# A decoder layer's last attention group: one query job, two output products and the tile order of the tail moved

### What is the reference?

```python
x = layernorm(x + state_space_scan(x))                   # 512 tokens x 512 columns
q = rms_norm(x @ Wq)                                     # 32 heads of 128, 8 key/value heads
k, v = rms_norm(kv @ Wk), kv @ Wv                        # kv = context and x, 768 rows for each batch
x = layernorm(x + softmax(q k^T / sqrt(128)) v @ Wo)
logits = x @ W_gate + b_gate                             # 8 experts, two chosen for each token
y_all = relu(x @ W_e + b_e)
x = layernorm(x + mean of the two chosen experts' y_all)
```

### Which lines change?

In the last group the fourth query job goes from slot 4 to slot 10 and its sum of squares from slot 5 to slot 11, on all engines. TensorE sums tile 0 of the last group's output products for heads 0 and 1 in slots 12 and 14. In the tail, tiles 0 and 1 are summed over all heads before tiles 2 and 3. VectorE adds the first two biases of the first expert ahead of the routing. `w_piece` and its waits, below, are not changed.

```diff
@@ -26,6 +26,8 @@
 
 LAG = 6
 WO_AT = (6, 7, 8, 9)
+WO_LAST = (12, 14)
+Q_LAST, SS_LAST = {2: 2, 10: 3}, {3: 2, 11: 3}
 Q_NEXT, Q_THIS = {10: 0, 14: 1}, {2: 2, 4: 3}
 SS_NEXT, SS_THIS = {12: 0, 15: 1}, {3: 2, 5: 3}
 A_AT, B_AT = (5, 6, 7, 8), (11, 12, 14, 15)
@@ -484,8 +486,9 @@
                 cq_of((0, h))
 
             def slot(g, s, ph, first=False, final=False):
-                if s in SS_THIS:
-                    cq_of((g, SS_THIS[s]))
+                this = SS_LAST if final else SS_THIS
+                if s in this:
+                    cq_of((g, this[s]))
                 if s in SS_NEXT and not final:
                     cq_of((g + 1, SS_NEXT[s]))
                 for c, at in enumerate(A_FIRST if first else A_AT):
...
@@ -1028,12 +1035,12 @@
                 dve.tensor_tensor(oT[1][:, 3, part], PO[:, part], oT[0][:, 3, part], ALU.subtract).then_inc(S["o_lo"], 1)
 
             o_low_half(0)
-            wo_add(KVH - 1, 0, fbank[0])
+            wo_add(KVH - 1, 0)
             wo_add(KVH - 1, 1, fbank[1])
             dve.wait_ge(S["wo_add"], 4 * KVH - 2)
             stats(2)
+            o_low_half(1)
             apply_norm(2)
-            o_low_half(1)
             xT_low(2)
             wo_add(KVH - 1, 2, fbank[2])
             wo_add(KVH - 1, 3, fbank[3])
@@ -1042,6 +1049,16 @@
             apply_norm(3)
             xT_low(3)
 
+            def bias(ep, u, t, first=False):
+                J = 8 * ep + 4 * u + t
+                dve.wait_ge(S["f_mm"], J + 1)
+                if not (first and u == 0 and t < 2):
+                    dve.wait_ge(S["relu_done"], J - 1)
+                dve.tensor_tensor(zb[t % 2], fbank[t], be_s[:, 2 * ep + u, :], ALU.add).then_inc(S["z_done"], 1)
+
+            dve.wait_ge(S["ld_be"], 16)
+            bias(0, 0, 0, first=True)
+            bias(0, 0, 1, first=True)
             dve.wait_ge(S["const_ready"], 4 + NE)
             for t in range(TT):
                 dve.wait_ge(S["lg_mm"], TT)
@@ -1063,14 +1080,6 @@
                     .then_inc(S["lg_eq"], 1)
             dve.wait_ge(S["lg_eq"], 2 * TT)
             dve.tensor_tensor(wsel[:, :, :], wsel[:, :, :], wtmp[:, :, :], ALU.add).then_inc(S["lg_w"], 1)
-            dve.wait_ge(S["ld_be"], 16)
-
-            def bias(ep, u, t, first=False):
-                J = 8 * ep + 4 * u + t
-                dve.wait_ge(S["f_mm"], J + 1)
-                if not (first and u == 0 and t < 2):
-                    dve.wait_ge(S["relu_done"], J - 1)
-                dve.tensor_tensor(zb[t % 2], fbank[t], be_s[:, 2 * ep + u, :], ALU.add).then_inc(S["z_done"], 1)
 
             def gather(J, t):
                 dve.wait_ge(S["relu_done"], J + 1)
@@ -1078,7 +1087,8 @@
 
             for u in range(2):
                 for t in range(TT):
-                    bias(0, u, t, first=True)
+                    if u or t > 1:
+                        bias(0, u, t, first=True)
                     if u or t:
                         if 4 * u + t > 4:
                             dve.wait_ge(S["acc_done"], 4 * u + t - 4)
@@ -1269,6 +1279,8 @@
                 for h in heads:
                     if t == 0 and h == 0:
                         pe.wait_ge(S["b_split"], g + 1)
+                        pe.wait_ge(S["o_lo"], 4 * g + (2 if len(heads) > 1 else 1))
+                    if t == 0 and h == 1:
                         pe.wait_ge(S["o_lo"], 4 * g + 2)
                     if t == 0 and h == 2:
                         pe.wait_ge(S["o_lo"], 4 * g + 3)
@@ -1326,21 +1338,25 @@
                 if first and s == 2:
                     pe.wait_ge(S["ss_read"], 2)
                 ss = None
-                if s in SS_THIS:
-                    ss = (g, SS_THIS[s])
+                this = SS_LAST if final else SS_THIS
+                if s in this:
+                    ss = (g, this[s])
                 if s in SS_NEXT and not final:
                     ss = (g + 1, SS_NEXT[s])
                 scores(g, s, n, first, ph, ss)
                 if s in WO_AT and not first:
                     t = WO_AT.index(s)
                     if t == 0:
-                        pe.wait_ge(S["q_lo"], 4 * g + 4)
+                        pe.wait_ge(S["q_lo"], 4 * g + (3 if final else 4))
                     else:
                         pe.wait_ge(S["wo_add"], 4 * g - 4 + t)
                     wo_job(g - 1, t)
-                if s in Q_THIS and not (first and s == 2):
-                    pe.wait_ge(S["q_lo"], 4 * g + Q_THIS[s])
-                    q_job(g, Q_THIS[s])
+                job = Q_LAST if final else Q_THIS
+                if s in job and not (first and s == 2):
+                    pe.wait_ge(S["q_lo"], 4 * g + job[s])
+                    if final and job[s] == 3:
+                        pe.wait_ge(S["wo_add"], 4 * g)
+                    q_job(g, job[s])
                 if not final:
                     if s in Q_NEXT:
                         pe.wait_ge(S["q_lo"], 4 * g + 4 + Q_NEXT[s])
@@ -1351,6 +1367,10 @@
                     pe.wait_ge(S["q_lo"], 3)
                 if not (first and s < LAG):
                     values(g, s, first)
+                if final and s in WO_LAST:
+                    if s == WO_LAST[0]:
+                        pe.wait_ge(S["q_lo"], 4 * g + 4)
+                    wo_job(g, 0, heads=(WO_LAST.index(s),))
 
 
             keys(TT - 1)
@@ -1378,24 +1398,22 @@
             values(KVH, 0)
             values(KVH, 1)
             pe.wait_ge(S["exp_done"], END - 1)
-            for t in (0, 1):
-                wo_job(KVH - 1, t, fbank[t], (0, 1))
+            wo_job(KVH - 1, 1, fbank[1], (0, 1))
             values(KVH, 2)
             values(KVH, 3)
+            for t in (0, 1):
+                wo_job(KVH - 1, t, (PG, fbank[1])[t], (2,))
+            for t in (0, 1):
+                wo_job(KVH - 1, t, (PG, fbank[1])[t], (3,))
+            values(KVH, 4)
+            values(KVH, 5)
             pe.wait_ge(S["exp_done"], END)
             for t in (2, 3):
-                wo_job(KVH - 1, t, fbank[t], (0, 1))
-            for h in (2, 3):
-                for t in (0, 1):
-                    wo_job(KVH - 1, t, fbank[t], (h,))
-            values(KVH, 4)
-            values(KVH, 5)
-            for t in (2, 3):
-                wo_job(KVH - 1, t, fbank[t], (2,))
+                wo_job(KVH - 1, t, fbank[t], (0, 1, 2))
+            xT_transpose(2)
             pe.wait_ge(S["o_lo"], 4 * KVH + 1)
             for t in (2, 3):
                 wo_job(KVH - 1, t, fbank[t], (3,))
-            xT_transpose(2)
 
             def logits(b):
 
```

More of the change, by code:

```diff
@@ L715, in slot @@
                 act.wait_ge(S["negb_done"], n + 1)
-                if s in SS_THIS:
-                    act.wait_ge(S["ss_read"], 4 * g + SS_THIS[s] + 1)
+                this = SS_LAST if final else SS_THIS
+                if s in this:
+                    act.wait_ge(S["ss_read"], 4 * g + this[s] + 1)
                 if s in SS_NEXT and not final:
@@ L726, in slot @@
                     p_high(g, s, first)
-                if s + 1 in Q_THIS and not (first and s + 1 == 2):
-                    q_evac(g, Q_THIS[s + 1])
+                job = Q_LAST if final else Q_THIS
+                if s + 1 in job and not (first and s + 1 == 2):
+                    q_evac(g, job[s + 1])
                 if s + 1 in Q_NEXT and not final:
@@ L985, in slot @@
                     recip(n, s)
-                if s in SS_THIS:
-                    ss_evac(g, SS_THIS[s], ring(ph + s)[3])
+                this = SS_LAST if final else SS_THIS
+                if s in this:
+                    ss_evac(g, this[s], ring(ph + s)[3])
                 if s in SS_NEXT and not final:
@@ L1001, in slot @@
                     wo_add(g - 1, WO_AT.index(s + 1))
-                if s + 1 in Q_THIS and not (first and s + 1 == 2):
-                    q_low(g, Q_THIS[s + 1])
+                job = Q_LAST if final else Q_THIS
+                if s + 1 in job and not (first and s + 1 == 2):
+                    q_low(g, job[s + 1])
                 if s + 1 in Q_NEXT and not final:
```

### What did one profiled run look like?

One profiled execution on the slowest core, in us unless ns is written; L12 is line 12 of the kernel. 1 busy time (PEld: TensorE's weight loads), 2 busy tenths in 40 slices (PEclk: granted clock), 3 DMA queues, 4 the chain that ended last, 5 costly groups with the idle time before them and its releaser, 6 DMA issues.

```text
span 802.9 us, 14634 instructions
## 1 busy us (share of the span) xinstructions
PE 729.3 (91%) x5448; PEld 450.4 (56%) x5448; DVE 592.9 (74%) x997; ACT 473.5 (59%) x1054; POOL 394.8 (49%) x347
## 2 busy tenths in 40 slices
PE   5459878889998999999999999999999998889995
PEld 2136444455445666676766766766666666544442
DVE  4998999994246886776876876877867768357665
ACT  4874687665456775675775764865766757123221
POOL 2799999945205325315225423442352254057881
PEclk8699999999999999999999999999999999999998
DMA  7801652214345888797795885984985878612211
GB/s 232 356 1 28 159 102 34 45 28 131 53 96 172 145 179 159 124 175 142 139 166 120 173 160 107 185 164 92 191 156 111 168 160 159 144 53 68 95 47 52
DMA packets 246451, 101.83 MB, mean 127 GB/s; under 512 B 230048, under 2 KB 230112, under 8 KB 245488
## 3 DMA queue, kind: packets, MB, share of 16 engines
q1 hardware_dynamic: 244432, 100.76, 58.4%
q10 hardware_dynamic: 1952, 0.19, 0.2%
HBM read 43.18 MB, written 1.11 MB: 55 GB/s over the span
## 4 chain that ended last, share of the span: by engine, by line
PE 47%; DVE 30%; ACT 8%; issue 6%; POOL 5%; DMA 3%; SPq 1%; ACTq 0%; DVEq 0%; POOLq 0%
PE SR L1426 9%; PE POG L1278 9%; DVE mx L983 6%; PE POG L1319 6%; PE POG L1255 5%; DVE SR L870 5%; DVE RA L963 4%; PE SR L1293 4%; PE POG L1129 3%; DVE negb L994 2%; DVE RB L963 2%; PE SR L1129 2%; PE SR L1298 2%; POOL RB L400 2%; PE SR L1264 2%
## 5 line engine op out<-in xcount | busy, mean ns | idle before, releaser
L723 ACT ACTIVATE RB<-SR,negb,cq 128x768 f32<-128x768 f32 x128 | 126.9, 991 | 132.1 <-DVE negb L994 130.3
L481 POOL TENSOR_TENSOR cq<-ssq,half 128x4 f32<-128x4 f32 x32 | 33.3, 1039 | 228.8 <-DVE ssq L957 228.8
L419 POOL TENSOR_TENSOR RB<-RB 128x512 f16<-128x512 f32 x96 | 136.7, 1424 | 8.0
L983 DVE TENSOR_REDUCE mx<-SR 128x1 f32<-128x768 f32 x128 | 121.3, 948 | 0.0
L1319 PE MATMUL POG<-RA,RB 128*128 128x128 f16 x768 | 105.7, 219 | 0.0
L1293 PE MATMUL SR<-kTc,RA 128*128 128x512 f16 x384 | 104.4, 381 | 0.9 <-ACT RB L723 0.9
L1319 PE MATMUL POG<-RA,Vc_hi 128*128 128x128 f16 x1024 | 92.8, 220 | 8.6 <-DMA RA<-RB 2.9
L417 POOL TENSOR_SCALAR RB<-RB 128x512 f16<-128x512 f32 x96 | 65.2, 679 | 53.5 <-PE POG L1278 39.4
L1319 PEld LDWEIGHTS POG<-RA,Vc_hi 128*128 128x128 f16 x1024 | 72.7, 98 | 26.7 <-issue 7.3
L1426 PE MATMUL SR<-RB 128*128 128x512 f16 x384 | 83.5, 379 | 2.8 <-DVE RB L897 1.7
L1255 PE MATMUL POG<-RB 128*128 128x512 f16 x360 | 82.6, 379 | 0.0
(11 more groups left out here) (145 smaller groups left out, 1292.6 us busy)
## 6 DMA issues: line engine op xcount, KB each, us to landing
RB<-wa SPq DMA_DIRECT2D x48, 256.0 KB, 3.8
RB<-wb SPq DMA_DIRECT2D x48, 256.0 KB, 3.7
RB<-scratch SPq DMA_DIRECT2D x16, 512.0 KB, 6.0
kTc<-pieces SPq DMA_DIRECT2D x4, 1024.0 KB, 8.4
RA<-be SPq DMA_DIRECT2D x1, 2048.0 KB, 8.2
RB<-xT SPq DMA_DIRECT2D x4, 256.0 KB, 3.8
Vc_hi<-pieces SPq DMA_DIRECT2D x1, 1024.0 KB, 17.8
RB<-pieces SPq DMA_DIRECT2D x1, 1024.0 KB, 19.7
```

The costliest lines, as they stand in the source:

```text
L419: last = pool.tensor_tensor(w[1][:, c, :], f[:, c, :], w[0][:, c, :], ALU.subtract)
L723: act.activation(Pb[s % RING], ring(ph + s)[0], ACT.Exp, scale=cq[:, h, t:t + 1], bias=negb[:, s:s + 1], accum_out=lsum[:, s:s + 1]).then_ ...
L983: dve.reduce_max(mx[:, s:s + 1], ring(ph + s)[0], AX.X).then_inc(S["mx_done"], 1)
```

### What were the times without the change?

| | us |
|---|---|
| median of 3 runs | 804.32 (802.47 to 805.65) |
| profiled execution | 804.72 |
| its span in the trace | 802.9 |
| TensorE busy with matmuls | 729.3 (91%) |
| VectorE, ScalarE, GpSimd busy | 592.9, 473.5, 394.8 |
| mean granted TensorE clock | 0.976 of full speed |
| one `cq` on GpSimd (mean of 32) | 1.039 |
| sum of squares of one head on TensorE, in the chain at 644.38 | 0.79 |
| TensorE's wait ahead of the second expert's first tile, at 721.26 | 1.08 |

### What happened to the run time?

New time over old: 1.0097, so slower.

The changed kernel takes 812.15 us (median of 6 runs, 809.98 to 814.74) against 804.99 us of the kernel before in the same runs: ratio 1.0097, 95% interval 1.0081 to 1.0112, so 0.97% slower. The profiled spans are 809.9 and 802.9 us.

A forecast was written before the change was run, and what follows sets the result against it. It took TensorE to bound slots 6 to 9 of the last group, then VectorE and ScalarE, then a dependent tail. Terms +11.7 - 6.1 - 1.1 + 1.3 = +5.8 us gave 810.0 us, between 805.0 and 815.0.

The forecast's parts named there:

- Slots 6 to 10: Last group: with query job and sum of squares gone from slots 4 and 5, these slots come about 3.4 us earlier.
- Slot 13: Last group on TensorE: begins near 683.5 instead of 671.8, behind slot 12's product awaiting output-side pieces, +11.7 us.
- The two sets of pieces: GpSimd, last group: query-side pieces run from near 665.1 to about 673.6; after cq, the output-side set ends near 682.8.
- The clock: TensorE: twelve idle microseconds can lower its clock to 0.50, as an early idle stretch did, +1.3 us.
- The tail: Slot 13 to the first expert's matmuls: 26.5 us instead of 32.6 as waits shrink, -6.1 us.
- Biases ahead of the routing: Expert stage: adding biases ahead of routing returns the 1.1 us wait, -1.1 us.
- The strongest way to the other side: Pieces at 1.8 us, clock holds, tail at bare matmuls: about 802 us; faster by over 0.5% had chance 0.08.

### Why was the prediction right?

The prediction was 810.0 us, between 805 and 815, slower at 0.65; the kernel took 812.15 us against 804.99.

The main cause is a queue on GpSimd. GpSimd takes its work in the order of its program. Its query-side weight pieces may overwrite the old weights only when the last query job has read them; with that job moved from slot 4 to slot 10, GpSimd stands still for 23.66 us, and they start at 665.95 and not at 649.26. The fourth head's cq and the output-side pieces stand behind them in GpSimd's order, so these end at 683.43 and not at 673.47. The change also puts a product that reads the output-side pieces into TensorE's slot 12, where none was. TensorE's program has everything of slots 13 to 15 behind that product, so all of it waits too: 12.04 us idle. That this wait is the cost was shown from three sides. With the query job alone put back into slot 4 the wait was 1.59 us and the kernel took 803.9 us. With the job and the products left where the change put them and GpSimd's order altered (output-side pieces first, and the next load of query-side weights behind the tail's transposes) the wait was gone and the kernel took 800.2 us. With GpSimd's pieces left as late as the change made them and the products taken out of slots 12 and 14 it took 802.3 us.

Step by step:

- Slots 6 to 10 were to come 3.4 us earlier, as the job and its sum of squares leave slots that TensorE fills: measured 3.5 us (slot 3 to slot 10 took 25.63 us, 29.14 before).
- Slot 13 was to begin 11.7 us later: measured 12.3 us, from 15.8 us lost between slots 10 and 13 less those 3.5. The two sets of pieces took 8.5 and 8.0 us; the forecast had put in 8.5 and 8.2.
- The clock was forecast to fall to half speed in the wait and to cost 1.3 us. It fell: the granted clock was 0.50 from 676 to 684 and 0.55 from 684 to 688. The term was too small: the product, the scores and the value matmuls behind the wait took 1.24, 1.92 and 1.45 us, where the same work at full clock took 0.64, 0.98 and 1.00 us, 2.0 us in all. No row had priced it, and the early stretch that it was read from does not show an idle TensorE losing its clock. There the mean was 0.59 already from 12 to 16 us, with TensorE busy throughout and idle only from 16.3 on:

```profile
12.00:16.00 4.00, 4.00 (x13) 2.92 (x11) 3.93 (x8) 2.98 (x6) 1.40 (x2) 0.59 0.81 270
```

  The Trainium skill (TensorE: Matmul & The Clock Gate, What's actually happening) says that an idle array gets half its pulses and that activity releases this; the trace of the changed kernel agrees, with 0.50 in the wait and 1.00 from 688 on.
- The tail was forecast to be 6.1 us shorter, with 1.3 us given back to the clock, so 4.8: measured 5.1 us (32.59 to 27.47). The size came out, the reason only in part, so that it came so near is in part luck. The forecast put all of it down to tile 0's early products and the new order of the sums. Two waits that went are worth 2.8 us: TensorE waited 0.45 us ahead of the first expert, where the kernel before waited 1.75, and not at all ahead of the last head's products, where the kernel before waited 1.53:

```profile
700.32 1.47 PE L1278 MATMUL SR<-RB,RA 128*128 128x512 f16 x6 [1.53 <-DVE RA L1028]
```

  Where the order was in but the long wait was not, the tail was shorter by 3.9 us (job back in slot 4), 3.6 us (GpSimd's output-side pieces first) and 2.9 us (no products in slots 12 and 14). The changed kernel does better than these although it also pays for the clock there. In the last two, GpSimd's pieces ran on for 9 and 11 us behind the start of slot 13; in the changed kernel no GpSimd instruction runs between 683.43 and the first layer norm at 706.08. But with the job back in slot 4 GpSimd was done before slot 13 as well, so an idle GpSimd is not what sets these two apart. They part at the start of the tail, the changed kernel first:

```profile
698.46 0.38 PE L1331 MATMUL POG<-RA,Vc_hi 128*128 128x128 f16 x4 [1.55 <-DVE RA L973]
```

```profile
689.88 0.40 PE L1331 MATMUL POG<-RA,Vc_hi 128*128 128x128 f16 x4 [2.43 <-DMA RA<-RA]
```

  Behind these rows the changed kernel kept a granted clock of 1.00; with the job back in slot 4 the clock was 0.59 from 690 to 694. How much each of these makes was not measured apart.
- Biases ahead of the routing were to return 1.1 us: between the first expert and the end the changed kernel took 0.83 us less. TensorE's wait of 1.08 us ahead of the second expert is gone, and a new one of 0.22 us, for a weight piece of GpSimd at 738.61, takes part of it back.

The strongest way to the other side was named as fast pieces and a tail cut to its bare matmuls, 802 us. The pieces took (8.5 + 8.0) / 8 = 2.1 us each and not 1.8, the clock did fall, and the tail kept waits, such as the 1.55 us above.

### What carries over to other kernels?

When a job moves later, look for what other engines do behind it: a wait for it at the head of an in-order queue holds back everything queued after it, also work that has nothing to do with the job. Two moves can each be nearly free (0.3% slower and no clear difference here) and cost near 7 us together, when the second puts a reader right where the first has just made the data late. A wait whose row names no releaser can be read by matching its end with the ends on other engines: 683.43 on GpSimd, 683.53 on TensorE.

### What did the runs show of the hardware?

VectorE's probability step (the low half of the probabilities) took longer with GpSimd at work beside it. The step of slot 13 took 1.01 us in the changed kernel, with GpSimd idle, and 1.96 us with GpSimd's output-side pieces put first, with a query-side piece under way. Timelines of VectorE, the changed kernel first:

```profile
689.58 1.01 DVE L968 SCALAR_TENSOR_TENSOR RB<-RB,rl 128x768 f16<-128x768 f32 x1
```

```profile
678.78 1.96 DVE L976 SCALAR_TENSOR_TENSOR RB<-RB,rl 128x768 f16<-128x768 f32 x1
```

The Trainium skill (SBUF — State Buffer, SBUF: two separate sides) says that a VectorE operation with two SBUF inputs and a GpSimd operation that reads SBUF take a shared pair of ports in turns, each for its whole instruction. These runs agree with it, as the step has two such inputs; they do not show what the two engines wait for inside.
